# Loads of x in portions, scores directly behind the attention, and centring and scaling of x1 by GpSimd

**Profiler page.** How to read it: one execution, slowest core, us unless ns; L and a number is a source line. 1 busy time by engine, 2 the same in 40 slices (tenths; PEclk the granted TensorE clock), 3 DMA queues, 4 the chain that set the end, 5 groups by cost and what they waited for, 6 DMA issues and landing times.

```text
span 151.4 us, 2588 instructions
## 1 busy us (share of the span) xinstructions
PE 133.8 (88%) x668; PEld 78.9 (52%) x669; DVE 108.7 (72%) x544; ACT 96.0 (63%) x185; POOL 53.8 (36%) x61
## 2 busy tenths in 40 slices
PE   6729997896769997998999899989989899999793
PEld 2127844462636475457546645854564446454353
DVE  3234558999787548787987888798577897857381
ACT  3001034724695899799889979988995668753600
POOL 5000207832122020572266048226402660623660
PEclk9985589999999999999999999999999999999998
DMA  3899300000000830038007402910646600291922
GB/s 64 236 260 400 127 0 2 0 0 4 0 0 4 204 78 4 0 83 198 35 7 195 121 0 55 229 37 11 174 108 157 155 0 6 61 234 30 252 60 69
DMA packets 9022, 13.85 MB, mean 92 GB/s; under 512 B 944, under 2 KB 3376, under 8 KB 9008
## 3 DMA queue, kind: packets, MB, share of 16 engines
q1 hardware_dynamic: 8144, 12.66, 32.4%
q10 hardware_dynamic: 864, 1.03, 2.8%
HBM read 12.50 MB, written 1.18 MB: 90 GB/s over the span
## 4 chain that ended last, share of the span: by engine, by line
PE 73%; ACT 10%; issue 8%; DVE 6%; ACTq 1%; DMA 1%
PE expert L947 18%; PE hidden L933 12%; PE hidden L934 9%; ACT L477 4%; ACT g_sb L477 4%; PE turned L891 4%; PE mixed L1018 3%; PE turned L994 3%; PE scores L986 3%; PE expert L918 2%; PE turned L959 2%; PE expert L902 2%; PE expert L912 2%; PE mixed L1006 1%; PE scores L947 1%
## 5 line engine op out<-in xcount | busy, mean ns | idle before, releaser
L477 ACT ACTIVATE g_sb<-hidden,b_f 128x512 f32<-128x512 f32 x64 | 40.8, 683 | 13.7 <-PE hidden L934 10.9
L933 PE MATMUL hidden<-x2t,w_hi 128*128 128x512 f32 x64 | 29.5, 460 | 5.6 <-ACT g_sb L477 5.6
L947 PE MATMUL expert<-g_sb,w_b 128*64 128x512 f32 x120 | 29.7, 607 | 0.6 <-ACT g_sb L477 0.5
L934 PE MATMUL hidden<-x2t,w_lo 128*128 128x512 f32 x64 | 25.3, 395 | 0.0
L718 DVE SCALAR_TENSOR_TENSOR yw<-expert,w_b,w_bc 128x512 f32<-128x512 f32 x30 | 21.8, 741 | 3.4 <-PE expert L947 3.1
L337 POOL TENSOR_TENSOR rstd<-ve,minus_half 128x4 f32<-128x4 f32 x8 | 8.1, 1012 | 38.5 <-DVE ve L657 38.5
L333 POOL TENSOR_TENSOR rstd<-ve,minus_half 128x4 f32<-128x4 f32 x8 | 8.1, 1014 | 36.3 <-DVE ve L609 36.3
L933 PEld LDWEIGHTS hidden<-x2t,w_hi 128*128 128x128 f32 x64 | 12.1, 189 | 14.9 <-issue 13.5
L361 POOL TENSOR_TENSOR y<-yw 128x512 f32<-128x512 f32 x8 | 10.3, 1286 | 13.9 <-DVE yw L718 7.3
L947 PEld LDWEIGHTS expert<-g_sb,w_b 128*64 128x64 f32 x120 | 7.1, 135 | 12.7 <-issue 7.5
L934 PEld LDWEIGHTS hidden<-x2t,w_lo 128*128 128x128 f32 x64 | 12.1, 189 | 1.0 <-issue 0.2
(11 more groups left out here) (152 smaller groups left out, 233.7 us busy)
## 6 DMA issues: line engine op xcount, KB each, us to landing
w_bc<-w_dram SPq DMA_DIRECT2D x30, 256.0 KB, 4.5
x_sb<-in_x SPq DMA_DIRECT2D x3, 768.0 KB, 13.8
out<-h_all SPq DMA_DIRECT2D x7, 128.0 KB, 1.9
x_sb<-in_x SPq DMA_DIRECT2D x2, 384.0 KB, 8.6
w_bc<-w_dram ACTq DMA_DIRECT2D x2, 256.0 KB, 5.4
w_cols_sb<-in_w_cols SPq DMA_DIRECT2D x1, 260.0 KB, 12.6
w_b<-in_w SPq DMA_DIRECT2D x1, 258.0 KB, 12.1
w_sb<-in_w ACTq DMA_DIRECT2D x1, 256.0 KB, 11.6
```

The lines of the kernel that those rows point to most:

```text
L477: nc.scalar.activation(g_sb[r % 2][e][:], hidden[e % 2][:], ACT.Gelu, bias=b1_f[:, e:e + 1]).then_inc(g_ready, 1)
L933: MM(hidden[e % 2][:], w1_hi[:, e], x2t[r % 2][:], start=True, stop=False)
L934: MM(hidden[e % 2][:], w1_lo[:, e], x2t[r % 2][:], start=False, stop=True).then_inc(hidden_done, 1)
L947: last = MM(pair_bank(d, q)[half * C:(half + 1) * C], w2_sb[:, 2 * q + half], g_sb[d % 2][2 * q + half][:], start=True, stop=True)
```

**Timings so far.**

| what | us |
|---|---|
| time, median of 3 (152.03 to 153.7) | 152.9 |
| the profiled execution: its own time | 153.16 |
| the profiled execution: span | 151.4 |
| busy: TensorE (share of the span) | 133.8 (88%) |
| busy: VectorE | 108.7 (72%) |
| busy: ScalarE | 96.0 (63%) |
| busy: GpSimd | 53.8 (36%) |

**Task.**

```python
# h = blur_pool(x): 32 sequences, 256 frames of 64 channels -> 128 frames
x = max_pool_same(x, 2, 1); x = conv(x, taps[3], per channel, SAME); x = max_pool_same(x, 2, 2)
# h = h + attention(layernorm(h)), causal, one head of 64
q, k, v = n @ Wq + bq, n @ Wk + bk, n @ Wv + bv
h = h + softmax(causal(q @ k.T / 8)) @ v
# h = h + experts(layernorm(h)), 8 experts of 64 -> 128 -> 64, the best two weighted
xn = layernorm(h) * gamma + beta
top_vals, top_idx = top_k(xn @ Wr + br, 2);  w = softmax(top_vals)
y = sum over e of  w_full[e] * (gelu(xn @ W1[e] + b1[e]) @ W2[e] + b2[e])
h = h + y
```

**Modification.** The first group of x is loaded alone, beside rows and attn, which ScalarE's queue loads. Group 1 is issued when rows has landed, group 2 when attn has; then come w1 (before on ScalarE's queue), groups 3 and 4, w1_cols and w2. In TensorE's steps the scores of tile p move from behind `up` 3 to directly behind the attention, ScalarE's copy of u moves ahead of the first GELU, and VectorE's `smallest` ahead of the last two `combine`. The normalised x1 of tiles 1 to 7 came from one small operation of VectorE (`shift_1`) and four of ScalarE (`scale_1`); now GpSimd subtracts the mean and multiplies by the reciprocal deviation, each in one operation. The folding of beta into b1 took eight operations on GpSimd; now it is one on GpSimd and two on VectorE. Declarations of tiles and semaphores are cut, and so is VectorE's wait for `centred1_ready` ahead of the mean's next overwrite.

```diff
@@ loads of x (SyncE), w1 from ScalarE's queue to SyncE's
-            for g in range(len(GROUPS)):
-                load_group(g)
+            load_group(0)
+
+            sp.wait_ge(rows_in, 16)
+            load_group(1)
+            sp.wait_ge(attn_in, 16)
+            load_group(2)
+            sp.dma_start(w1_sb[:], w1).then_inc(w1_in, 16)
+            load_group(3)
+            load_group(4)
...
-            act.dma_start(w1_sb[:], w1).then_inc(w1_in, 16)
@@ GpSimd
+            def scale_1(n):
+                pool.wait_ge(mom1_ready, n + 1)
+                if n >= 2:
+                    pool.wait_ge(xh1_ready, n)
+                nc.gpsimd.tensor_tensor(centred1[:], batches(h_all, n), mom1[:, :, 0:1].to_broadcast([P, J, C]),
+                                        ALU.subtract).then_inc(centred1_ready, 1)
+                turn_spread_1(n)
+                pool.wait_ge(centred1_ready, n)
+                pool.wait_ge(rstd1_ready, n + 1)
+                if n >= 2:
+                    pool.wait_ge(x1_turned, n - 1)
+                nc.gpsimd.tensor_tensor(xh1[n % 2][:].rearrange("p i s c -> p s i c"),
+                                        centred1[:].rearrange("p (s i) c -> p s i c", s=2),
+                                        rstd1[n % 2][:].rearrange("p (s i) -> p s i", s=2).unsqueeze(3).to_broadcast([P, 2, 2, C]),
+                                        ALU.mult).then_inc(xh1_ready, 1)
...
-                nc.gpsimd.tensor_tensor(b1_part[0][:], w1_cols_sb[:, 0:E * C].rearrange("p (e c) -> p e c", e=E),
-                                        beta_rows.unsqueeze(1).to_broadcast([P, E, C]), ALU.mult).then_inc(b1_step, 1)
-                for i in range(6):
-                    pool.wait_ge(b1_step, i + 1)
-                    own = C >> (i + 1)
-                    nc.gpsimd.tensor_tensor(b1_part[i + 1][:], b1_part[i][:, :, 0:own], b1_part[i][:, :, own:2 * own],
-                                            ALU.add).then_inc(b1_step, 1)
-                pool.wait_ge(b1_step, 7)
-                nc.gpsimd.tensor_tensor(b1_f[:], b1_part[6][:].rearrange("p e c -> p (e c)"), w1_cols_sb[:, E * C:E * C + E],
-                                        ALU.add).then_inc(b1_ready, 1)
+                nc.gpsimd.tensor_tensor(b1_part[:], w1_cols_sb[:, 0:E * C].rearrange("p (e c) -> p e c", e=E),
+                                        beta_rows.unsqueeze(1).to_broadcast([P, E, C]), ALU.mult).then_inc(b1_part_ready, 1)
 
             turn_spread_1(0)
-            turn_spread_1(1)
+            scale_1(1)
+            turn_spread_2(0)
             fold_b1()
-            turn_spread_2(0)
...
                 if live(p + 1):
-                    turn_spread_1(p + 1)
+                    scale_1(p + 1)
                 turn_spread_2(t)
@@ ScalarE, step(k)
                 take_probs(t)
+                take_u(p)
                 gelu(r, 0)
                 gelu(r, 1)
                 share_gap(r)
-                take_u(p)
                 for e in range(2, 6):
                     gelu(r, e)
-                scale_1(p + 1)
                 gelu(r, 6)
@@ ScalarE, start
-            scale_1(1)
             exps(0)
...
-            share_gap(0)
             gelu(0, 0)
             gelu(0, 1)
-            scale_1(2)
+            share_gap(0)
...
-            scale_1(3)
@@ VectorE, step(k)
                 take_v(p)
-                shift_1(p + 1)
...
+                smallest(p)
                 combine(d, 2)
                 combine(d, 3)
-                smallest(p)
@@ VectorE, start
-            shift_1(1)
...
             take_even(3)
+            dve.wait_ge(b1_part_ready, 1)
+            V.tensor_reduce(b1_sum[:], b1_part[:], AX.X, ALU.add).then_inc(b1_sum_ready, 1)
+            dve.wait_ge(b1_sum_ready, 1)
+            V.tensor_tensor(b1_f[:], b1_sum[:], w1_cols_sb[:, E * C:E * C + E], ALU.add).then_inc(b1_ready, 1)
             rank(0)
-            shift_1(2)
             choose(0)
             residual(1)
             moments_2(1)
+            pool_z(3)
             weigh(0)
-            pool_z(3)
...
-            shift_1(3)
@@ TensorE, step(k)
                 attend(t)
+                score(p)
                 up(r, 2)
                 up(r, 3)
-                score(p)
@@ TensorE, start
+            turn_probs(0)
             blur_odd_first(2)
-            turn_probs(0)
+            attend(0)
             blur_odd_rest(2)
-            attend(0)
```

More of the change, by code:

```diff
@@ L88, in audio_tower @@
         w1_cols_sb = sb("w1_cols_sb", [P, E * C + E])
-        b1_part = [sb(f"b1_part{i}", [P, E, C >> i]) for i in range(7)]
+        b1_part = sb("b1_part", [P, E, C])
+        b1_sum = sb("b1_sum", [P, E])
         w1_hi = sb("w1_hi", [P, E, H], F32R)
@@ L105, in audio_tower @@
         rstd1 = [sb(f"rstd1_{i}", [P, J]) for i in range(2)]
-        shift1 = [sb(f"shift1_{i}", [P, J]) for i in range(2)]
+        centred1 = sb("centred1", [P, J, C])
         xh1 = [sb(f"xh1_{i}", [P, 2, 2, C]) for i in range(2)]
@@ L162, in audio_tower @@
         wqk_t_ready = sem("wqk_t_ready")
-        b1_step = sem("b1_step")
+        b1_part_ready = sem("b1_part_ready")
+        b1_sum_ready = sem("b1_sum_ready")
         b1_ready = sem("b1_ready")
@@ L183, in audio_tower @@
         rstd1_ready = sem("rstd1_ready")
-        shift1_ready = sem("shift1_ready")
+        centred1_ready = sem("centred1_ready")
         xh1_ready = sem("xh1_ready")
@@ L385, in step @@
                 add_third(d)
-            turn_spread_1(2)
+            scale_1(2)
             turn_spread_2(1)
-            turn_spread_1(3)
+            scale_1(3)
             for k in range(3, TILES):
@@ L429, in exps @@
                                          scale=-1.0).then_inc(probs_ready, 1)
[L431 to L438, removed]
             def take_x2(r):
@@ L600, in moments_1 @@
                 dve.wait_ge(stats1_ready, n + 1)
+                if n >= 2:
+                    dve.wait_ge(centred1_ready, n - 1)
                 for j in range(J):
@@ L609, in variance_1 @@
                 V.tensor_scalar(ve1[:], mom1[:, :, 1], EPS, None, ALU.add).then_inc(ve1_ready, 1)
[L611 to L616, removed]
             def take_v(p):
```

**Outcome.** Change in run time: -3.2%.

| | kernel before | changed kernel |
|---|---|---|
| time, median of 4 (us) | 152.47 (150.74 to 153.7) | 147.22 (146.7 to 147.27) |
| the profiled execution: its own time | 153.16 | 147.22 |
| the profiled execution: span | 151.4 | 145.4 |

The ratio of the times is 0.9684, with a 95% interval of 0.9594 to 0.9774: 3.2% faster.

A forecast was written before the change was run, and what follows sets the result against it. The prediction took the start to be bound by load waits and the lowered clock behind them, and the steady steps by a nearly full TensorE: 152.9 - 7 + 0.4 = 146.3 us, range 142.8 to 150.2.

The forecast's parts named there:

- TensorE starts up to 3.9 us earlier: Start: loading only portion 0 beside rows and attn lands attn_sb before the warm-up ends, removing up to 3.9 us of idling.
- The clock should stay high; about 4 us more should go: Start: without the idle gap TensorE's clock stays high, taking about 4 us off the 10.2 us to the second h_all.
- Portion 1 becomes the next limit; 1 us off: Start: portion 1 of x now waits for rows_in and becomes the next limit, reducing the gain by 1 us.
- both terms above: Start: the 3.9 us from TensorE's earlier beginning and the 4 us from the clock staying high.
- the start's sum: Start: earlier beginning, higher clock and portion 1's wait together, about 3.9 + 4 - 1 = 7 us gained.
- +0.1 us for each of four steps: Steady steps: scores can fill 0.53 us of idling, but u's 0.38 us copy delays the first GELU; +0.1 us each.
- Nothing from centring and scaling on GpSimd in the steps, at most 1 us in the start: Centring and scaling on GpSimd free ScalarE where it waited anyway: no gain in steps, at most 1 us in the start.

**Why the prediction was right, and where it missed.**

The main cause of the measured gain is the start. The change lets the weights of the attention land 4.3 us earlier, because one portion of x is loaded beside them and no longer all five and w1, and TensorE then hardly idles, so its clock stays high. The normalised x of tile 0 starts at 12.62 instead of 21.21 us, 8.6 us earlier. The loads alone, without the rest of the change, put it at 12.65 us, and with them alone the kernel took 144.61 to 145.13 us in three executions and 147.06 to 147.3 us in three, against 150.88 to 153.86 us of the kernel before. Of this gain the steady steps give back up to 3 us, because VectorE's `smallest`, which masks the scores and finds the least of each row, was moved ahead of two `combine` operations that TensorE waits for; with that one move undone the kernel took 144.21 us instead of 147.22.

- **"TensorE starts up to 3.9 us earlier."** Right: 4.32 us, from 10.39 to 6.07. A little more than the idling, because the 12 products on zeros also ended earlier, at 5.70 instead of 6.49 us. That is luck: nothing in the change touches them, and they took 4.09 to 5.30 us in three executions. The landing of attn took 9.1 us from its issue beside all five portions of x and w1, and 4.8 us beside one portion; how much w1 had in that was not tried. The Trainium skill ("DMA: Bandwidth & Descriptors", "Issuing engines are not separate DMA queues") says that transfers started from different engines run on the same 16 DMA engines and interleave; the trace agrees, since attn is on ScalarE's queue and the portions of x are on SyncE's, and attn still landed 4.3 us sooner with fewer of them beside it.
- **"The clock should stay high; about 4 us more should go."** Right: the stretch from the first real product to the second h_all took 5.94 us instead of 10.21, 4.3 us less, and the granted clock is 1.0 where it was 0.5, the two levels of 2.4 and 1.2 GHz. It was also shown by itself: with 32 instead of 12 products on zeros, and the loads as before, the clock stayed at 1.0 and the second h_all came at 16.16 instead of 20.60 us. The Trainium skill ("TensorE: Matmul & The Clock Gate", Part 1) says that the clock is granted by how busy the engine has lately been; this pair of traces agrees. How much time it is worth depends on the execution: the profiled ones lie 4.4 us apart (148.72 against 153.16), but the medians only 1.9 us (149.11 against 150.99), as the kernel before was often at the lower clock for less time (149.4 to 151.0 us at mean granted clocks of 0.974 to 0.985, where the profiled one had 0.962). So the 4 us hold for the execution that the prediction read, and the typical one had less to win.
- **"Portion 1 becomes the next limit; 1 us off."** The wrong load: VectorE waited 0.77 us for portion 1, but both terms above came out in full. What limited the start was w1, which is issued behind portion 2, at 6.40 us, instead of at 1.82: TensorE waited 1.09 us for it, and tile 0's turned x was taken up 7.5 us earlier instead of 8.6. By product 2 of the first tile's experts that was made up: it starts 8.84 us earlier, and 8.58 us with the loads alone. Between the profiled executions the start's sum was 8.8 us against the 7 forecast.
- **"+0.1 us for each of four steps."** This is the step that failed. The period, the time from one steady step to the next, grew by 0.75 us, from 13.39 to 14.14. The pricing of what it looked at, the scores and the copy of u, was right: with `smallest` in its old place the scores behind the attention gave 13.46 us, and with the scores put back too 13.38 us, 0.08 us a step. What it put at nothing, without a reason, was the third move. `smallest` takes 0.9 us on VectorE; standing ahead of `combine` 2 and 3 it keeps them from emptying the PSUM bank that the next `down`, the experts' second layer, writes, and TensorE waited 0.59 us for it in each step. With only this move undone, the period fell by 0.68 us and the time from 147.22 to 144.21 us. The two were measured in different series; within one series, the kernel with only the scores and the copy of u put back took 146.64 us, 2.4 us more than that with only `smallest` put back.
- **"Nothing from centring and scaling on GpSimd in the steps, at most 1 us in the start."** Right for the steps: with both orders put back, but GpSimd's two operations kept, the period was 13.38 us against 13.39 before. ScalarE's busy time fell from 96.0 to 87.2 us, all from waiting time. In the start it gained nothing either: in that same kernel product 2 of the first tile's experts starts at 33.66 us, and with the loads alone at 33.67. The 0.26 us between 8.58 and 8.84 us are gone once both orders of the steady step are put back.

The sum was 152.9 - 7 + 0.4 = 146.3 us, the measurement 147.22. That it came so near is in part luck, as two misses nearly cancelled. Between the profiled executions the start won 1.8 us more than forecast, and the four steps lost 2.55 us instead of 0.4 (not four times 0.75, since the first of them took 13.84 us before). Another 0.3 us went behind them, and the profiled execution before was 0.26 us above the median that the sum began with.

Open: the loads alone took 144.6 to 145.1 us in half of the executions and 147.1 to 147.3 us in the others, and in one of the latter the clock fell again near 34.6 us, behind 1.65 us of idling. The changed kernel idles 0.57 us there and its clock held at 1.0. In the 16 executions of the changed kernel and its three variants, all with its reordered start, the mean granted clock was never below 0.994, where the loads alone had 0.972 in three of six. This suggests that the reordered start steadies the clock, but no run took that reordering apart.

**What to carry to other kernels.**

Price every move of a change, also one that removes no work: an operation of 0.9 us moved ahead of another on an engine with slack (VectorE was 75% busy) cost up to 3 us, because the other engine's next product waited for what stood behind it. Before moving something earlier, look at what it delays and whether a bank or a buffer comes free there. At the start of a kernel, load what the first product needs with as little as possible beside it, and count the idling of TensorE twice: once as time, and once for the clock behind it.

**What the runs showed of the hardware that was not expected.**

- The clock fell behind less idling than the 3.9 us of the kernel before, and it fell while TensorE was already busy again. After 2.30 us of idling it fell at about 12.1 us, 1.9 us into the work; after 1.65 us (the loads alone) at about 34.6 us, 1 us into it. The idling does not decide it alone: the kernel before idled 1.65 us ahead of the same product, from 40.60 to 42.25 us, and the kernel with 32 products on zeros 1.66 us, and in both profiles the clock stayed at 1.0.
- The same kernel pays differently from one execution to the next. The kernel before ran at 149.4 to 151.0 or at 153.0 to 153.5 us in one series, with mean clocks of 0.974 to 0.985 and 0.952 to 0.963; the changed kernel, whose clock stays up, varied by 0.6 us in four runs.
- The products on zeros took 0.43 us each at first and 0.21 us later, though the granted clock reads 1.0 from the start. The halving came at another time in each execution: at about 4.0 us with the loads alone, 4.9 us in the changed kernel, 5.4 us in the kernel with 21 of them and 6.2 us in that with 32, and not within the 12 of the kernel before, which ended at 6.49 us. So 12 of them took 4.09 us, 4.51 us or 5.30 us.
